# Four batch rows, two attentions: moving the second attention's output product, its norms, its expert loads and the end of a row

### Which function is being tuned?

```python
x = _layernorm(x + _L0_attn_ref(x, ...))   # 16 heads of 8, two softmaxes per head, no mask
x = _layernorm(x + _L0_ffn_ref(x, ...))    # FP4-quantised gate, up and down, hidden 352
x = _layernorm(x + _L1_attn_ref(x, ...))   # 16 heads of 64 on 4 key heads, rotary, causal
x = _layernorm(x + _L1_ffn_ref(x, ...))    # 8 experts, one per token, hidden 512
# in _L1_ffn_ref
xn = (xt - mu) * jax.lax.rsqrt(var + LN_EPS) * ln_g + ln_b
h = relu(jnp.einsum('te,td,edf->tf', onehot, xn, W1) + b1[idx])
y = (jnp.einsum('te,tf,efd->td', onehot, h, W2) + b2[idx]) * gates
```

### What does the change do?

The product with Wo leaves the end of `attention1` and is done in eight pieces in the slots from (-1, 0) to (0, 1) of the next `overlap`, behind that slot's maxima; the last quarter of the FP4 gate and up product goes to slot (-1, 1). The sum, the norm and the routing behind the product move some slots later, the FP4 block's VectorE work some slots earlier. The second of the two norms takes its variance from the first one's (`both_scales`: the variance times the square of the first scale) and not from statistics of its own. On SyncE the sorted tokens and the expert weights are loaded after the row maxima of group 3 and later, not from group 1 on, and the next row's input ahead of the finished row's output. The experts' tiles start seven slots later; GpSimd does two rounds of the FP4 rounding ahead of the scatter. The experts' bias is added in slot (5, 2); the gate, the last sum and the last norm of a row are done inside the next `attention1`, at its pairs 12, 13 and 15, in buffers of their own, and TensorE waits ahead of that attention's projections only for the experts' last tile. The last row is finished after everything else.

```diff
+ROW_PRODUCTS = {(-1, 0): (0, 1), (-1, 1): (2,), (-1, 2): (3, 4), (-1, 3): (5,), (0, 0): (6,), (0, 1): (7,)}
+LAST_GATE_UP = (-1, 1)
 SILU = {(-4, 1): 0, (-4, 3): 1, (-3, 1): 2, (-3, 3): 3}
-GATE_UP_V = {33: 0, 34: 1, 35: 2, 36: 3}
+GATE_UP_V = {33: 0, 34: 1, 35: 2}
...
-SORTED_TURN = {(5, 0): 0, (5, 2): 1, (6, 0): 2}
+SORTED_TURN = {(6, 3): 0, (7, 1): 1, (7, 3): 2}
 UP, DOWN1 = {}, {}
 for _n in range(2 * NTILE):
-    _at = 25 + 35 * _n // (2 * NTILE)
+    _at = 32 + 32 * _n // (2 * NTILE)
...
-    n = 4 * s + c - lead - 26
+    n = 4 * s + c - lead - 33
...
-WEIGHTS_AFTER = {1: (0, 1, 2), 2: (3, 4, 5), 3: (6, 7, 8), 5: (9,), 6: (10,)}
+WEIGHTS_AFTER = {3: (0, 1, 2), 4: (3, 4, 5), 5: (6, 7, 8), 6: (9, 10)}
...
+FINISH_V = (12, 13, 15)
...
+        yt = sb("yt", [P, NT, E])
...
                     if 1 <= r:
+                        if g == 3:
+                            fetch_sorted(r - 1)
                         for j in WEIGHTS_AFTER.get(g, ()):
                             fetch_expert(r - 1, j)
-                        if g == 1:
-                            fetch_sorted(r - 1)
                 if 1 <= r:
                     store_sorted(r - 1)
...
                 overlap(r)
-                if 1 <= r:
-                    give_out(r - 1)
                 if r + 2 < BATCH:
                     fetch(r + 2)
                     store_parts(r + 2)
                     load_terms(r + 2)
                     fetch_again(r + 2)
+                if 1 <= r:
+                    give_out(r - 1)
...
                 for g in range(NG):
                     if k < BATCH:
                         max_parts0(k, g)
+                    if hidden and g == 2:
+                        pool.wait_ge(hs_ready, r + 1)
+                        next(rounds)
+                        next(rounds)
                     if 0 <= i and g == 2:
                         scatter_tokens(i)
-                    if hidden and g in (2, 3):
-                        if g == 2:
-                            pool.wait_ge(hs_ready, r + 1)
-                        next(rounds)
                     if hidden and g == 3:
...
+            def both_scales(i):
+                dve.wait_ge(stdC, 3 * i + 1)
+                step(dve.reciprocal(stC[:, 1], stC[:, 0])); settle()
+                step(dve.tensor_tensor(var2, mvC[:, :, 1], stC[:, 1], ALU.mult)); settle()
+                dve.tensor_tensor(var2, var2, stC[:, 1], ALU.mult).then_inc(varC, 1)
...
             def experts_stream(s, c, i):
 
-                if (s, c) == (-1, 0):
+                if (s, c) == (0, 2):
                     dve.wait_ge(y1_ready, i + 1)
                     dve.wait_ge(xn_turned, min(i + 3, BATCH))
                     dve.wait_ge(bo_added, i + 1)
-                    dve.tensor_tensor(ZC[:, :, :], X[:, :, :], tiles(5), ALU.add).then_inc(att1_sum, 1)
-                if (s, c) == (-1, 1):
+                    dve.tensor_tensor(ZC[:, :, :], X[:, :, :], tiles(6), ALU.add).then_inc(att1_sum, 1)
+                if (s, c) == (1, 0):
                     dve.wait_ge(att1_sum, i + 1)
                     centre(ZC, bnC, mvC, varC)
-                if (s, c) == (-1, 3):
+                if (s, c) == (1, 2):
+                    both_scales(i)
+                if (s, c) == (1, 3):
                     if i:
                         dve.wait_ge(row_out, 16 * i)
-                    scale(ZC, XP, mvC, stC, stdC, 3 * i + 1, lnC)
-                if (s, c) == (0, 1):
+                    for t in range(NT):
+                        ins = dve.tensor_scalar(XP[:, t], ZC[:, t], mvC[:, t, 0:1], stC[:, 1, t:t + 1], ALU.subtract, ALU.mult)
+                        if t < NT - 1:
+                            step(ins)
+                    ins.then_inc(lnC, 1)
+                if (s, c) == (2, 1):
+                    dve.wait_ge(stdC, 3 * i + 2)
+                    step(dve.reciprocal(inv2, stC[:, 0])); settle()
+                    dve.wait_ge(lnC, 3 * i + 1)
+                    dve.tensor_tensor(ZC[:, :, :], XP[:, :, :], inv2.rearrange("p (t a) -> p t a", a=1).broadcast_to([P, NT, E]),
+                                      ALU.mult).then_inc(lnC, 1)
                     dve.wait_ge(xc_turned, i + 1)
                     dve.tensor_copy(xTC[:, :], ps[:, RB, :]).then_inc(xTC_ready, 1)
-                if (s, c) == (0, 3):
-                    centre(XP, bnC, mvC, varC)
-                if (s, c) == (1, 1):
+                if (s, c) == (2, 3):
                     dve.wait_ge(logits_ready, i + 1)
                     step(dve.tensor_tensor(L, ps[:, RB, 0:NT * NE].rearrange("p (t n) -> p t n", t=NT), every(br_sb[:, :]), ALU.add)); settle()
                     step(dve.tensor_reduce(top, L, AX, ALU.max)); settle()
                     step(dve.tensor_tensor(IS, L, each(top), ALU.is_equal))
                     dve.tensor_tensor(OG, L, each(top), ALU.subtract).then_inc(lc_ready, 1)
-                if (s, c) == (1, 3):
+                if (s, c) == (3, 0):
                     settle()
                     step(dve.tensor_tensor(IS, IS, every(rank), ALU.mult)); settle()
                     step(dve.tensor_reduce(mw, IS, AX, ALU.max)); settle()
                     step(dve.tensor_tensor(OH, IS, each(mw), ALU.is_equal)); settle()
                     dve.tensor_copy(oh16, OH).then_inc(oh16_ready, 1)
-                if (s, c) == (2, 1):
-                    scale(XP, ZC, mvC, stC, stdC, 3 * i + 2, lnC)
-                if (s, c) in ((2, 3), (3, 1), (3, 3)):
-                    place_tokens(i, 2 * s + c // 2 - 5)
+                if (s, c) in ((3, 2), (3, 3), (4, 0)):
+                    place_tokens(i, 4 * s + c - 14)
                 if (s, c) == (4, 1):
                     dve.wait_ge(le_ready, i + 1)
                     step(dve.tensor_reduce(se, EX, AX, ALU.add)); settle()
...
                     dve.wait_ge(oh_turned, i + 1)
                     dve.tensor_copy(ohT, ps[0:NE, RB, :]).then_inc(ohT_ready, 1)
                     dve.wait_ge(oh_ready, i + 1)
+                if (s, c) == (5, 2):
+                    dve.wait_ge(bias2_ready, i + 1)
+                    dve.tensor_tensor(XP[:, :, :], XP[:, :, :], tiles(RB), ALU.add).then_inc(bias2_added, 1)
...
-                if (s, c) == (17, 2):
-                    dve.wait_ge(bias2_ready, i + 1)
-                    dve.wait_ge(scattered, 16 * NT * (i + 1))
-                    step(dve.tensor_tensor(ZC[:, :, :], XP[:, :, :], tiles(6), ALU.add)); settle()
+
+            def finish_row(i, piece):
+
+                if piece == 0:
+                    dve.wait_ge(bias2_added, i + 1)
                     dve.wait_ge(yt_in, 16 * NT * (i + 1))
                     for t in range(NT):
-                        ins = dve.scalar_tensor_tensor(ZC[:, t], yt[:, t], gate[:, t:t + 1], ZC[:, t], ALU.mult, ALU.add)
+                        ins = dve.scalar_tensor_tensor(XP[:, t], yt[:, t], gate[:, t:t + 1], XP[:, t], ALU.mult, ALU.add)
                         if t < NT - 1:
                             step(ins)
                     settle()
                     ins.then_inc(moe_sum, 1)
+                elif piece == 1:
                     dve.wait_ge(moe_sum, i + 1)
-                    centre(ZC, bnC, mvC, varC)
-                if (s, c) == (18, 0):
-                    scale(ZC, XP, mvC, stC, stdC, 3 * i + 3, lnC)
+                    centre(XP, bnC, mvC, varC)
+                else:
+                    scale(XP, XP, mvC, stC, stdC, 3 * i + 3, lnC)
...
+                if r > 0 and (s, c) == LAST_GATE_UP:
+                    gated(r, NT - 1, 0)
                 part = lambda t, n: t[:, 704 * n:704 * n + 704]
-                if (s, c) in ((0, 0), (0, 2)):
-                    if c == 0:
+                if (s, c) in ((-1, 3), (0, 0)):
+                    n = s + 1
+                    if n == 0:
                         dve.wait_ge(hid_done, NT * (r + 1))
                         dve.wait_ge(xq_ready, r + 1)
-                    block_max(part(hl, c // 2), 704, 22 * c)
-                if (s, c) == (1, 0):
+                    block_max(part(hl, n), 704, 44 * n)
+                if (s, c) == (0, 1):
                     block_scale(1408)
-                if (s, c) in ((1, 2), (2, 0)):
-                    n = s - 1
+                if (s, c) in ((0, 3), (1, 1)):
+                    n = s
+                    if r and n == 0:
+                        dve.wait_ge(y1_ready, r)
                     settle()
                     step(over_scale(part(hl, n), part(ha, n), 704, 44 * n))
-                if (s, c) in ((2, 2), (3, 0)):
+                if (s, c) in ((1, 2), (2, 0)):
                     settle()
-                    step(powers(part(ha, s - 2), part(hc, s - 2)))
-                if (s, c) in ((3, 2), (4, 0)):
+                    step(powers(part(ha, s - 1), part(hc, s - 1)))
+                if (s, c) == (2, 0):
+                    step(shifts(part(hc, 0)))
+                if (s, c) == (2, 2):
                     settle()
```

(77 more changed lines are left out.)

### Where does the old version spend its time?

How to read it: one execution, slowest core, us unless ns; L and a number is a source line. 1 busy time by engine, 2 the same in 40 slices (tenths; PEclk the granted TensorE clock), 3 DMA queues, 4 the chain that set the end, 5 groups by cost and what they waited for, 6 DMA issues and landing times.

```text
span 1309.3 us, 20064 instructions
## 1 busy us (share of the span) xinstructions
PE 1027.1 (78%) x7121; PEld 525.3 (40%) x7121; DVE 784.8 (60%) x1821; ACT 642.1 (49%) x1581; POOL 424.7 (32%) x512
## 2 busy tenths in 40 slices
PE   2698757899989775998998875999989728799744
PEld 1122321233455421554455431454455518345534
DVE  4788348883787395762776476761776351566421
ACT  1177513774475153775367143676266405156313
POOL 3000110301787004001787102201586330387311
PEclk7579955889999855998999665998998958799957
DMA  5300071000030004111012003211000032100051
GB/s 152 89 3 2 31 180 34 2 2 10 1 97 10 1 2 128 51 34 40 8 58 49 1 2 103 75 34 32 9 1 1 1 132 77 39 1 2 1 185 61
DMA packets 54305, 56.83 MB, mean 43 GB/s; under 512 B 13688, under 2 KB 46016, under 8 KB 53440
## 3 DMA queue, kind: packets, MB, share of 16 engines
q1 hardware_dynamic: 53184, 53.47, 14.1%
q0 software_dynamic: 1024, 2.10, 0.5%
HBM read 43.16 MB, written 16.20 MB: 45 GB/s over the span
## 4 chain that ended last, share of the span: by engine, by line
PE 54%; DVE 18%; ACT 9%; issue 8%; DMA 4%; SPq 3%; POOL 3%; POOLq 0%; ACTq 0%; DVEq 0%
PE ps L1539 9%; DVE mx L941 8%; PE ps L1568 7%; PE ps L1522 6%; PE ps L1583 5%; PE ps L1603 4%; PE ps L1613 4%; PE ps L1369 3%; ACT PROB L1227 3%; PE ps L1676 3%; PE ps L1456 2%; PE ps L1363 2%; DMA qst<-mrow 2%; PE ps L1497 2%; PE ps L1554 1%
## 5 line engine op out<-in xcount | busy, mean ns | idle before, releaser
L941 DVE TENSOR_REDUCE mx<-ps 128x1 f32<-128x512 f32 x512 | 323.5, 684 | 97.8 <-PE ps L1497 95.6
L1227 ACT ACTIVATE PROB<-ps 128x512 f32<-128x512 f32 x512 | 276.8, 603 | 179.4 <-PE ps L1522 177.9
L570 POOL TENSOR_SCALAR PROB<-PROB,rsum 128x128 f32<-128x128 f32 (+3 forms) x224 | 229.4, 1036 | 63.0 <-DVE rsum L1072 62.6
L1269 ACT ACTIVATE PROB<-ps,mx 128x128 f32<-128x128 f32 (+3 forms) x256 | 132.9, 525 | 154.5 <-DVE mx L1067 152.2
L1522 PE MATMUL ps<-qst,kst 27*128 27x512 bf16 x512 | 145.3, 452 | 58.7 <-DMA qst<-mrow 40.8
L1497 PE MATMUL ps<-kst,qst 24*128 24x512 bf16 x512 | 158.3, 479 | 39.0 <-DVE mx L941 27.4
L1539 PE MATMUL ps<-PROB,v 128*32 128x256 f32 x2048 | 183.3, 451 | 3.0 <-ACT OREG L1236 2.6
L1067 DVE TENSOR_REDUCE mx<-ps 128x1 f32<-128x128 f32 (+3 forms) x256 | 113.1, 484 | 69.8 <-PE ps L1586 69.7
L551 POOL CAST mparts<-mx 128x16 bf16<-128x16 f32 x32 | 7.0, 217 | 451.3 <-DVE mx L941 405.2
L1603 PE MATMUL ps<-cst,PROB 128*128 128x128 f32 x640 | 113.3, 298 | 30.1 <-ACT PROB L1284 9.8
L1522 PEld LDWEIGHTS ps<-qst,kst 27*128 27x128 bf16 x512 | 33.1, 93 | 192.7 <-ACT PROB L1227 100.8
(11 more groups left out here) (211 smaller groups left out, 1383.6 us busy)
## 6 DMA issues: line engine op xcount, KB each, us to landing
wexp<-expert_rows SPq DMA_DIRECT2D x44, 514.0 KB, 4.9
qk_terms<-RREG SPq DMA_DIRECT2D x48, 128.0 KB, 2.1
kst<-qk_terms SPq DMA_DIRECT2D x16, 192.0 KB
qst<-qk_terms SPq DMA_DIRECT2D x16, 192.0 KB
RREG<-sorted_x SPq DMA_DIRECT2D x4, 704.0 KB, 6.0
sorted_y<-RREG SPq DMA_DIRECT2D x4, 704.0 KB, 3.9
expert_rows<-in_L_ffn_W_dram SPq DMA_DIRECT2D x1, 2048.0 KB
expert_rows<-in_L_ffn_W_dram SPq DMA_DIRECT2D x4, 512.0 KB
```

What stands on the lines that cost most here:

```text
L570: pool.tensor_scalar(tile, tile, rsum1[:, 2 * v + half:2 * v + half + 1], None, ALU.mult).then_inc(scaled1, 1)
L941: dve.tensor_reduce(mx0[:, ga % 2, col:col + 1], ps[:, max_bank(k, MAX_SLOT[n]), :], AX, ALU.max, negate=True).then_inc(slot0_free, 1)
L1227: act.activation(prob0[:, s % 2, q % 4, q % 8 // 4], ps[:, s0_banks[q % len(s0_banks)], :], ACT.Exp, scale=float(HD0) ** -0.5).then_inc(ex ...
L1269: act.activation(prob1[:, half, at:at + w], ps[:, a1_bank(v, half), 0:w], ACT.Exp, bias=mx1[:, col:col + 1], accum_out=sum1[:, col:col + 1 ...
```

### What were the times without the change?

| | before |
|---|---|
| median of 3 runs | 1311.98 us (1310.96 to 1313.03) |
| the profiled execution, its own time | 1311.07 us |
| its span in the trace | 1309.3 us |
| mean granted TensorE clock | 0.826 of full speed |
| TensorE busy | 1027.1 us, 78% |
| VectorE busy | 784.8 us, 60% |
| ScalarE busy | 642.1 us, 49% |
| GpSimd busy | 424.7 us, 32% |
| chain that ended last | TensorE 54%, VectorE 18%, ScalarE 9%, no visible wait 8%, DMA 4% |

### What was expected?

At the seams between stages one engine was taken to bound the kernel while the others stand. Terms: 12 + 12 + 17 - 3 + 2 - 4 = 36 us, partly lost to the next limit: 1281 us, range 1264 to 1300.

### What happened to the run time?

Run time went down by 3.5%.

| | before | changed |
|---|---|---|
| median | 1312.51 us of 4 runs (1310.96 to 1315.56) | 1265.02 us of 4 runs (1262.91 to 1266.83) |
| ratio | | 0.9646, 95% interval 0.9609 to 0.9683 |
| span of the profiled execution | 1309.3 us | 1264.3 us |
| mean granted TensorE clock | 0.826 | 0.843 |
| busy: TensorE, VectorE, ScalarE, GpSimd | 1027.1, 784.8, 642.1, 424.7 us | 1021.1, 786.8, 641.5, 424.9 us |

A forecast was written before the change was run, and what follows sets the result against it.

The forecast's parts named there:

- The product in pieces: End of second attention: first maxima start about 9 us earlier, counted as 6 us in two of four seams, 12 us.
- The row maxima ahead of the expert weights: SyncE's loads: with the maxima first, 6 of 10.9 us saved in each of two stages, 12 us.
- the next limit: VectorE in the maxima, TensorE behind them: takes up some of the 36 us, leaving a forecast of 1281 us.
- The finish off the seam: Between experts and next projections: 3 us twice and 11 us once, 17 us; 1 us lost in each of three second attentions.
- The weights loaded later: Last two stages, where nothing hides the later loading: about 2 us lost in each, 4 us.
- One norm from the other's variance: Last two stages: one norm's statistics less saves about 1 us in each, 2 us.
- The strongest way to the other side: GpSimd's early rounds and late weights delay maxima and expert tiles some 10 us in four stages: 1316 us; slower 0.07.

### Why was the prediction right, and its sum too low?

The measured time, 1265.02 us, lies 1 us inside the lower end of the forecast range of 1264 to 1300 us, so with a little more gain it would have been outside. The terms added up to 36 us, 5 us were taken off for a next limit, and the forecast was 1281, 31.5 us less than the time before; 47.5 us came. **The main cause of the gain is idle time of TensorE (282.2 us before, 243.2 us after), at the seams of the stages and in one stall in the middle of the first maxima, and no single part of it: taken back alone from the changed kernel, the output product in pieces was worth 21.3 us (1286.28 against 1265.02) and the finishing of a row inside the next attention 18.4 us (1283.38); the order of SyncE's loads, put alone into the kernel before, gave 17.0 us (1295.0 against 1312.01).** The three add up to 57 us, more than the 47.5. That suggests that they overlap, but the runs with the product put back spread over 11 us (1278.9 to 1290.11), so it is not shown.

- *The product in pieces: 6 us at each of two seams.* The mechanism was right. With the product put back in one piece those stages were 10.9 and 6.9 us longer, of which 6.6 and 5.1 us were idle time of TensorE, as sized, and 4.3 and 1.8 us the same work at a lower granted clock (0.84 and 0.86 against 0.86 and 0.88); whether the clock follows from the change was not shown. VectorE had been busy 8.43 of 22 us at the seam and TensorE 15.66, so both had room, and the changed kernel used it (14.68 and 18.02). The claim that it helps only where first maxima follow was wrong: 3.4 us were lost in the stage to the end of row 3's attention too, which has none. There the last gate and up product and the FP4 block's maxima no longer wait behind the product; that this is the reason was not run.
- *The row maxima ahead of the expert weights: 6 us in each of two stages.* The stall was 12.5 us of TensorE's time in one wait; with the loads one group later and nothing else changed, the 65th first maximum ended 11.9 us sooner in the second of these stages, and the two stages were 6.9 and 8.4 us shorter. So the term was a little low for this part alone, and its cause is shown: SyncE works its list in order, and the load of the row maxima stood behind loads whose numbers were not there yet.
- *Some of it will be taken up by the next limit (VectorE in the maxima, TensorE behind them): 5 us.* The runs show one such loss, behind the maxima and of another kind. With the loads one group later, the 576 matmuls between the 65th and the last first maximum took TensorE 65.97 us instead of 61.77, at a granted clock of 0.86 instead of 0.96: the clock stayed at its lower level until 81 us behind the attention's end in both kernels, so the time that the stall gave back was worked at the lower level.
- *The finish off the seam: 3 us twice and 11 us once, less 1 us for each attention that takes it in, 14 us net.* The finish put back cost 18.4 us by the medians and 13.9 us by the three stages. Gross and return were both larger than said: the last projections start 10.9, 9.9 and 8.1 us later with the finish ahead of them, and the attentions with the finish in them are 6.2, 4.7 and 4.1 us longer. I had read the 4.7 us between the experts' bias product and the projections as the price at the first two seams; that was the price while the tiles ended early, and the change moves the tiles seven slots later.
- *Why the finish costs the attention more than 1 us.* In the first of the three attentions, 6.2 us longer than with the finish ahead of it, TensorE was idle 3.3 us more (14.5 against 11.2 us) and busy 2.9 us more with the same work (87.3 against 84.4); the granted clock of its last 21 us was 0.59 against 0.84, and why is not shown. About as much as the idle part goes to ScalarE: the finish's square root stands in the middle of its exponentials, and each direction loads a table. The changed kernel's chain there:

```profile
661.61 0.45 DVE mx L1097
662.09 0.62 ACT PROB L1303 x2
...
663.82 1.28 ACT L1181
665.11 0.30 ACT stC L1181
665.43 1.28 ACT L1303
...
667.31 0.86 ACT PROB L1303 x3
```

  Two loads of 1.28 us and 0.30 us of square root are 2.9 us; VectorE's gated sum, 1.29 us at 657.31 us, is on the same chain. How the 3.3 us divide between them was not run. The Trainium skill (ScalarE: Activation LUTs, Table sets: the hidden batching unit) has the rule that exp then sqrt takes two table loads and that activations are best batched by set. By that rule, the trace agrees: two loads of 1.28 us stand around this one square root.
- *The weights loaded later: 2 us lost in each of the last two stages.* This step was wrong in sign. With the loads and the tiles later alone in the kernel before, the last two stages were 6.7 and 3.8 us shorter. In the changed kernel's last stage the first turn of the sorted tokens started 31.1 us after the attention's end instead of 35.2, and the experts' last product ended at 56.7 instead of 62.1. Before, the first three weights were loaded while the scatter of the tokens ran, and the scatter was the one that was waited for. The DMA view of the last stage gives the median from issue to landing, before:

```profile
sorted_x<-ZC,slot POOLq DMA_INDIRECT x4, 5.0
```

  and changed:

```profile
sorted_x<-ZC,slot POOLq DMA_INDIRECT x4, 2.2
```

  With the loads and the tiles later alone in the kernel before, the scatter takes 2.2 us and the first turn comes at 31.7 us; with the loads one group later, where the weights still go ahead of the sorted tokens in this stage, it comes at 34.8. The Trainium skill (DMA: Bandwidth & Descriptors, SWDGE vs HWDGE vs iDMA) has the DMAs of GpSimd and of SyncE generate their descriptors for the same 16 engines. The trace agrees in so far as the scatter landed later beside the weights than alone.
- *One norm from the other's variance: 1 us in each of the last two stages.* In the last one, from the product's end to the first scatter, before took 12.60 us (1237.41 to 1250.01) and the changed kernel 12.03 us (1197.93 to 1209.96): 0.6 us. It was not run alone.
- *The strongest way to the other side*, GpSimd's rounds and the late weights holding up row maxima and tiles, did not come. With the rounds behind the scatter, in the kernel before with loads and tiles later, TensorE stood until 1075.41 us for the hidden values, 43.0 us into that stage; in the changed kernel it had them at 37.0. The scatter itself starts 3.6 us later in the stage to row 2's end (59.6 against 56.0 us), and the first turn of the sorted tokens all the same at 81.2 against 81.1.

The stage to the end of row 3's attention gained most, 15.4 us, of which the forecast had about 9 (11 for the finish, less 1 for its return, 1 for the norm, less 2 for the weights). There the finish put back cost 4.0 us and the product put back 3.4, and the loads and tiles later alone in the kernel before gained 6.7. The scatter landed in 2.23 us instead of 6.15 at its last part. What the FP4 block's earlier place adds, by which its first hidden tile is turned before the sorted tokens are there, was not run.

### What carries over to other kernels?

Where one engine works alone at the end of a stage, look at the other's busy time in that stretch: if both have room, cutting the work into pieces between the next stage's first instructions gives back most of it. A gain that seems to be gone further on in a stage may have been spent on other work that the same change moved; only the kernel with that one part taken back tells. In a queue that works in order, a load whose numbers come late holds up every load behind it, and of two transfers at the same time the one that is waited for should go alone. When a stall is gone and the stage gains less than the stall, compare the busy time of the same instructions and the granted clock before looking for a new wait.

### What did the runs show of the hardware?

- The indirect scatter from GpSimd took 2.2 us from issue to landing alone and 5.0 us (median of four, last stage) beside three loads of 514 KB from SyncE.
- In the middle of the first maxima TensorE ran at 1.2 GHz, the lower of its two levels. In the kernel before, it was busy 9.42 of the 16.2 us from 757.8 to 774 us, waiting mostly for VectorE (sum, norm and maxima) between, and the granted clock was then 0.50 from 774 to 800 us; in the changed kernel it was 0.53 from 768 to 800 us, so the change did not raise it there:

```profile
774.00:800.00 26.00, 22.42 (x152) 6.62 (x156) 24.23 (x64) 15.51 (x28) 2.66 (x8) 0.50 0.01 1
```

```profile
768.00:800.00 32.00, 26.35 (x185) 8.39 (x181) 25.80 (x61) 14.56 (x29) 14.66 (x15) 0.53 0.03 10
```

- Taking the stall of 12.5 us out of a stretch at the lower level, by loading one group later, did not shorten that stretch: it lasted 61.5 us with the stall (762.2 to 823.7) and 61.4 us without it (755.8 to 817.2), and the 576 matmuls behind the 65th first maximum took 4.2 us longer. In the changed kernel the lower level came for 44 us (754 to 798.4) and again from 801.8 to 812.0 us, 81 us behind the attention's end as in the other two. The mean granted clock of the whole kernel was 0.826 before, 0.824 with the loads one group later and 0.843 in the changed kernel; what raised it in the last was not run.
- A gather that GpSimd issues is not free for the stage behind it: its four issues took from 1084.43 to 1089.24 us, and the rotary sum that the next projections need stood behind them.
